# Value groups issued in twos and row maxima turned ahead of the searches: one change in a planner of two attentions

## The chip, the cores and the metric

The kernel runs on one core of one Trainium2 chip. The metric is the device time of one execution in microseconds. Its engines are TensorE (PE, with its weight loads as PEld), VectorE (DVE), ScalarE (ACT), GpSimd (POOL) and SyncE (SP), each with a queue that is worked off in order, and 16 DMA engines.

## The reference

The input x is 4 batches of 1024 tokens with 128 features. Six layers follow each other: a gated feed-forward with block-wise FP4 rounding, an attention with its own feed-forward, the FP4 feed-forward again, a linear layer with a low-rank part, a second attention, and the linear layer again. Both attentions have 16 heads; the second is causal, with queries and keys of 40 dimensions:

```python
# first attention
q = apply_rope(q); k = apply_rope(k); q = q * (1.0 / jnp.sqrt(jnp.float32(hd)))
attn = jax.nn.softmax(jnp.einsum('bhqd,bhkd->bhqk', q, k), axis=-1)
out = jnp.einsum('bhqk,bhkd->bhqd', attn, v)
...
# second attention
q = jnp.concatenate([q_content, q_rope], axis=-1)
k = jnp.concatenate([k_content, k_rope], axis=-1)
scores = jnp.einsum('bhqd,bhkd->bhqk', q, k) * scale
scores = jnp.where(causal[None, None], scores, jnp.float32(-jnp.inf))
attn = jax.nn.softmax(scores, axis=-1)
out = jnp.einsum('bhqk,bhkd->bhqd', attn, v)
```

## The kernel before, in words

The layers run as stages with a barrier between them. One function, `attention(a)`, emits both attentions. It works on 16 groups (a batch and 4 heads each), and each group is cut in two halves of 512 queries; i counts these 32 halves. For each half there are four kinds of work on PE:

- **F, a search** (`find`, line 1217): a bf16 product of 128 queries with up to 1024 keys, in pieces of at most 512 columns. DVE takes the maximum of each row (line 1296 in the first attention, line 1300 with the causal mask in the second). Two searches can be in PSUM at a time (FIND_SLOTS), 16 make up one half.
- **T, a turn** (`turn_rowmax`, line 1226): POOL negates and splits the 16 columns of row maxima of a half into three bf16 parts (lines 1173 to 1182); PE transposes them, ACT copies them out of PSUM (line 1315), one DMA stores them to DRAM (line 1099) and another loads them into the rows of the query tile (line 1107), so that the next product subtracts the maximum by itself.
- **S, a score** (`score`, lines 1241 and 1246): the product of 128 keys with up to 512 queries, transposed, for one head; ACT takes the exponential (line 1336). Three PSUM banks hold scores (SCORE_BANKS). The first score of a half waits for the row maxima and for the query and key parts. Four scores, one per head, are a group of keys: 8 groups in each half of the first attention; 4 or 8 in the second, where those that cross the diagonal are narrower (512, 384, 256, 128 columns).
- **V, a value group** (`pv`, line 1259): four fp32 products of the probabilities of one group with the values, each in its own 32 columns of the array. In the trace it is 8 matmuls (x8), as fp32 takes two. Four groups of probabilities have room (PROBS).

The order of this work on PE is written out by a planner, `plan()`, that steps through the work on the host with assumed durations. At each step it lists what is ready, takes a turn if one is ready, a value group if its group lies at least two behind and neither ACT nor DVE is about to run dry, and otherwise a score or a search. It assumes 90 ns for going into a value group from other work and 90 ns for coming back. Between two scores its order isn't kept exactly: `plan()` hands over four counts for each score, and the PE loop emits first the early searches, then the value groups, then the late searches, and then the turns.

In the second attention ACT issues the store and the load of the row maxima; in the first SP does. SP loads the query and key parts of the groups ahead, in the second attention one piece behind the first score of each key group. ACT's table for the exponential is loaded before the first exponential of each attention.

Of the kernel before, what the change touches and what calls it, by code (L numbers as in the profile page):

```python
# [20 lines left out]
ACT = mybir.ActivationFunctionType  # L21
# [9 lines left out]
HG = 4  # L31
# [52 lines left out]
def build(nc, t):  # L84
    ctx = ExitStack()
    with ctx:
# [5 lines left out]
        def sem(name):  # L92

            stage_sems.append(nc.alloc_semaphore(name=name))
            return stage_sems[-1]
# [21 lines left out]
        ident = sb("ident", [P, P])  # L117
# [17 lines left out]
        started = nc.alloc_semaphore(name="started")  # L135
# [746 lines left out]
        def attention(a):  # L882
# [6 lines left out]
            ph = phase()  # L889
# [12 lines left out]
            groups = [(i, kt) for i in range(NB) for kt in range(key_end(i % 2) // P)]  # L902
# [15 lines left out]
            def plan():  # L918

                early, valued, late, turned = [], [], [], []
                now = act = dve = 0.0
# [3 lines left out]
                last = None  # L927
                gap = ["F", 0]
                early_f = 0
                owed = None  # L930
                FAR = 1e15
                while u < UNITS or v < len(groups):
# [20 lines left out]
                    at_hand = [x for x, r in ready.items() if r <= when + 1]  # L953
                    hungry = "S" in at_hand and act - when < 1000 or "F" in at_hand and dve - when < 1000
                    if "T" in at_hand:
                        kind = "T"
                    elif "V" in at_hand and u // HG - v >= 2 and not hungry:
                        kind = "V"
                    elif "S" in at_hand and "F" in at_hand:
                        if a.strips == 2 and last in ("S", "F"):  # L960
                            kind = "F" if last == "S" else "S"
                        else:
                            kind = "S" if act < dve else "F"
                    else:
                        kind = "F" if "F" in at_hand else "S" if "S" in at_hand else "V"
# [31 lines left out]
                    elif kind == "T":  # L997
                        now = when + cost + 60
                        act = max(act, now + 210) + 260
                        free_at[(u + k) % SCORE_BANKS] = act + 60  # L1000
                        arrived[k] = act + 5500
                        k += 1
                    else:
# [3 lines left out]
                        if v + 1 == first_group[groups[v][0] + 1]:  # L1007
                            owed = groups[v][0]
                            if u == UNITS:
                                copied[owed] = now  # L1010
                        v += 1
                    last = kind
                early.append(early_f)
                valued.append(v)
                late.append(f)
                turned.append(k)
                return early, valued, late, turned

# [3 lines left out]

            early, valued, late, turned = plan()
            assert late[-1] == len(pieces) and valued[-1] == len(groups) and turned[-1] == NB
# [18 lines left out]
            with ExitStack() as local:  # L1043
# [30 lines left out]
                pv_done = sem(ph + "pv_done")  # L1074
                out_copied = sem(ph + "out_copied")
                out_stored = [sem(ph + f"out_stored{s}") for s in range(SLOTS)]
                pieces_of = [[(c, x, strip, *run) for x in range(2) for run in stretches([p[x] for p in products], a.longest)
# [32 lines left out]
                with nc.Block() as block:  # L1110
# [93 lines left out]
                    def _(pe):  # L1204
# [60 lines left out]
                        for u in range(UNITS + 1):  # L1265
# [3 lines left out]
                            while v < valued[u]:  # L1269
                                pv(v)  # L1270
                                v += 1
                            while f < late[u]:
                                find(f)
                                f += 1
                            while k < turned[u]:
                                turn_rowmax(k)
                                k += 1
                            if u == 0:
# [26 lines left out]
                    def _(act):  # L1305
# [5 lines left out]
                        def copy_turned(i):  # L1311
# [4 lines left out]
                                           big[0:3 * NFIND, score_bank(slot), 0:P // 2].bitcast(BF16)).then_inc(exp_done, 1)  # L1316

                        stored = loaded = 0
                        for u in range(UNITS):
# [596 lines left out]
```

## Time and profile before

| | |
|---|---|
| median of 3 runs | 2384.68 us (2384.66 to 2386.48) |
| the profiled execution | 2380.96 us, of which the span is 2378.8 us |
| PE busy | 1856.6 us (78%), 10773 matmuls |
| DVE busy | 1635.0 us (69%) |
| ACT busy | 1313.5 us (55%) |
| POOL busy | 434.8 us (18%) |
| first attention, from its first search to its last value group | 322.4 to 997.3 us |
| second attention, the same | 1635.0 to 2289.8 us |

The span runs from the first to the last instruction. Busy shares are means over stages that differ; the stretches of the two attentions are read by themselves. A matmul's busy time reaches beyond the start of the next one, so costs on PE are read from start to start.

### The profile page before, as it was taken

To read this page: it belongs to the slowest core of one execution; us is meant where nothing else is said; L and a number is where in the kernel's file an instruction comes from. 1 tells how busy PE (TensorE), PEld (TensorE's weight loads), DVE (VectorE), ACT (ScalarE), POOL (GpSimd) and SP (SyncE) were. 2 spreads that over 40 slices of the span, in tenths; PEclk is the share of its full clock that TensorE was granted. 3 is DMA by queue.
4 is the path that set the end of the run, shared out by engine and by line. 5 is a ranking of instruction groups with operands and counts; after the bars stand their busy time and mean duration, and the time that the engine had idled before them with its cause. 6 is when DMAs were issued, how large, how long until landed. Compare 5 with 4: busy or idle time off the path is not lost. (4 is left out here: it accounts for less than half of the span.)

```text
span 2378.8 us, 32621 instructions
## 1 busy us (share of the span) xinstructions
PE 1856.6 (78%) x10773; PEld 811.3 (34%) x10773; DVE 1635.0 (69%) x2675; ACT 1313.5 (55%) x2675; POOL 434.8 (18%) x559
## 2 busy tenths in 40 slices
PE   1673749999999999668475577773689999999974
PEld 0452302222222222136354452321234444444423
DVE  5885658999999999231797249994366666666613
ACT  1452517888888888624442524551346656566532
POOL 1002520000000000050000239992000000000002
PEclk9776959999999999969677568885889999999977
DMA  1000320101010100110000104444424333343121
GB/s 48 1 1 25 66 68 20 30 20 31 19 32 19 33 19 19 27 34 0 1 0 1 33 20 156 153 156 129 127 68 122 109 116 97 114 119 110 55 48 36
DMA packets 80716, 135.85 MB, mean 57 GB/s; under 512 B 16313, under 2 KB 65359, under 8 KB 72865
## 3 DMA queue, kind: packets, MB, share of 16 engines
q1 hardware_dynamic: 77900, 132.82, 19.4%
q8 instruction: 82, 1.34, 0.2%
q10 hardware_dynamic: 2656, 1.05, 0.2%
q14 instruction: 78, 0.63, 0.1%
HBM read 88.44 MB, written 45.38 MB: 56 GB/s over the span
## 5 line engine op out<-in xcount | busy, mean ns | idle before, releaser
L1336 ACT ACTIVATE p_probs<-banks 128x512 f32<-128x512 f32 (+3 forms) x1792 | 875.3, 554 | 321.2 <-PE banks L1241 309.7
L1241 PE MATMUL banks<-p_q,p_k 51*128 51x512 bf16 (+8 forms) x2560 | 709.6, 353 | 34.2 <-issue 18.9
L1296 DVE TENSOR_REDUCE p_rowmax<-banks 128x1 f32<-128x1024 f32 x512 | 602.3, 1220 | 55.6 <-PE banks L1217 41.9
L1217 PE MATMUL banks<-p_k,p_q 48*128 48x512 bf16 (+4 forms) x1792 | 527.4, 370 | 80.1 <-DMA p_k<-first_k_parts 30.7
L1300 DVE CUSTOM_DVE_ANT_0 p_masked_scores<-banks,p_unmasked 128x896 f32<-128x896 f32 (+7 forms) x512 | 381.1, 757 | 259.2 <-issue 205.5
L1259 PE MATMUL banks<-p_probs,p_v 128*32 128x512 f32 (+3 forms) x3584 | 433.1, 560 | 6.2 <-ACT p_outs L1309 5.4
L1241 PEld LDWEIGHTS banks<-p_q,p_k 51*128 51x128 bf16 (+2 forms) x2560 | 231.8, 97 | 524.2 <-ACT p_probs L1336 332.6
L1217 PEld LDWEIGHTS banks<-p_k,p_q 48*128 48x128 bf16 (+1 forms) x1792 | 130.1, 97 | 235.4 <-DVE p_rowmax L1296 70.8
L709 DVE TENSOR_TENSOR p_parts<-p_rest,p_parts 128x512 bf16<-128x512 f32 x96 | 134.5, 1401 | 21.6 <-ACT p_parts L729 19.3
L257 POOL TENSOR_TENSOR rstd<-var_eps,minus_half 128x8 f32<-128x8 f32 x28 | 45.9, 1639 | 539.5 <-DVE var_eps L235 539.5
L738 POOL TENSOR_TENSOR p_whole<-p_rot 128x512 f32<-128x512 f32 x80 | 128.2, 1603 | 68.3 <-DVE p_rot L703 38.4
L1175 POOL CAST p_rm_parts<-p_rowmax 128x16 bf16<-128x16 f32 x64 | 12.6, 196 | 612.8 <-DVE p_rowmax L1296 610.6
L746 POOL TENSOR_TENSOR p_rest<-p_whole,p_parts 128x512 f32<-128x512 f32 x96 | 123.8, 1296 | 0.6 <-ACT p_parts L725 0.6
L1259 PEld LDWEIGHTS banks<-p_probs,p_v 128*32 128x32 f32 x3584 | 73.8, 108 | 137.0 <-issue 84.8
L1246 PE MATMUL banks<-mask_kq,ident_bf 128*128 128x128 bf16 x512 | 111.2, 221 | 0.0
L599 PE MATMUL banks<-ident,p_h_u 128*128 128x128 f32 (+1 forms) x192 | 45.2, 426 | 80.2 <-DVE p_h_u L546 80.2
L1173 POOL TENSOR_SCALAR p_rowmax<-p_maxes 128x16 f32<-128x16 f32 x32 | 8.1, 252 | 541.5 <-DVE p_maxes L1300 541.5
L720 ACT CAST p_parts<-p_whole 128x512 bf16<-128x512 f32 x80 | 49.4, 618 | 96.5 <-POOL p_whole L738 96.5
L729 ACT CAST p_parts<-p_rest 128x512 bf16<-128x512 f32 x96 | 59.5, 620 | 50.0 <-POOL p_rest L746 50.0
L1315 ACT COPY p_rm_turned<-banks 48x128 bf16<-48x128 bf16 x64 | 16.5, 258 | 119.9 <-PE banks L1226 118.1
L1395 DVE RECIPROCAL p_inverse<-p_sums 64x512 f32<-64x512 f32 x4 | 13.1, 3316 | 81.9 <-DMA p_sums<-attention_out 81.9
L588 PE MATMUL banks<-gu_t,p_z_t 128*128 128x352 f32 x128 | 62.3, 575 | 8.2 <-ACT p_up L464 4.9
(192 smaller groups left out, 2018.7 us busy)
## 6 DMA issues: line engine op xcount, KB each, us to landing
p_q<-second_q_parts SPq DMA_DIRECT2D x96, 320.0 KB
p_k<-second_k_parts SPq DMA_DIRECT2D x96, 320.0 KB
second_k_parts<-p_parts SPq DMA_DIRECT2D x32, 384.0 KB, 2.5
second_q_parts<-p_parts SPq DMA_DIRECT2D x32, 384.0 KB, 2.5
attention_out<-p_outs SPq DMA_DIRECT2D x256, 18.0 KB
p_k<-first_k_parts SPq DMA_DIRECT2D x64, 64.0 KB
p_o_t<-attention_out SPq DMA_DIRECT2D x32, 128.0 KB
first_k_parts<-p_parts SPq DMA_DIRECT2D x32, 96.0 KB, 1.9
```

What stands on the lines that cost most here:

```text
L588: nc.tensor.matmul(bank(GATE + k % 2, FI), lhs, gu_t[:, 0:FI], start=True, stop=True)
L709: nc.vector.tensor_tensor(parts[:, s, 2, :], rest[:, s, :], parts[:, s, 1, :], ALU.subtract).then_inc(part2_done, 1)
L729: nc.scalar.copy(parts[:, s, 1, :], rest[:, s, :]).then_inc(part1_done, 1)
L738: nc.gpsimd.tensor_tensor(whole[:, s, :], rot[:, turn % TURNS, 0, :], rot[:, turn % TURNS, 1, :], ALU.add).then_inc(whole_added, 1)
L746: nc.gpsimd.tensor_tensor(rest[:, s, :], whole[:, s, :], parts[:, s, 0, :], ALU.subtract).then_inc(rest_done, 1)
L1217: last = nc.tensor.matmul(big[:, find_bank(i, n) + half, 0:w], operand(qe, s, 0, j, r, q0, q0 + P), operand(ke, s, 0, j, r, c0, c0 + w), s ...
L1241: last = nc.tensor.matmul(big[:, score_bank(slot), c0 - half * BANK:BANK], operand(ke, s, c, j, r, kt * P, (kt + 1) * P), operand(qe, s, c ...
L1246: nc.tensor.matmul(big[:, score_bank(slot), c0 - half * BANK:c0 - half * BANK + P], ident_bf[:], mask_kq[:], start=False, stop=False)
L1259: last = nc.tensor.matmul(big[32 * j:32 * j + 32, OUT, c0:BANK], vs[g % SLOTS][:, kt, j, :], probs[:, n % PROBS, j, c0:BANK], start=(kt == ...
L1296: nc.vector.tensor_reduce(rowmax[:, x, at:at + 1], src[:, 0:w], AX.X, ALU.max, negate=True).then_inc(found, FOUND)
L1300: nc.vector.tensor_tensor_reduce(masked_scores[:, find_no(i, n) % FIND_SLOTS, 0:w], src[:, 0:w], unmasked[:, S - w:S], 1.0, NEG, ALU.add, ...
L1336: nc.scalar.activation(probs[:, n % PROBS, heads[u % HG], c0:BANK], big[:, score_bank(slot), c0:BANK], ACT.Exp, scale=scale).then_inc(exp_ ...
```

## The change

Four edits. (1) In the causal attention the planner gets a condition `lone`: a value group isn't taken, after other work, before the exponentials of the group behind it are done as well; and a second rule takes a second value group straight behind the first. (2) `plan()` notes with each turn how many search pieces were issued before it (`turn_at`), and the PE loop emits a turn at that place among the late searches, in both attentions. (3) ACT does one exponential of a single element, and waits for it, at the start of each attention. (4) A semaphore for it.

```diff
+                paired_v = False
...
+                    lone = a.causal and last != "V" and v + 1 < len(groups) and exp_at.get((v + 2) * HG - 1, FAR) > when
                     if "T" in at_hand:
                         kind = "T"
-                    elif "V" in at_hand and u // HG - v >= 2 and not hungry:
+                    elif "V" in at_hand and u // HG - v >= 2 and not hungry and not lone:
+                        kind = "V"
+                    elif "V" in at_hand and a.causal and last == "V" and paired_v:
                         kind = "V"
...
                         arrived[k] = act + 5500
+                        turn_at.append(f)
                         k += 1
...
+                    paired_v = kind == "V" and last != "V"
                     last = kind
...
+                warmed = sem(ph + "warmed")
...
-                            while f < late[u]:
-                                find(f)
-                                f += 1
-                            while k < turned[u]:
-                                turn_rowmax(k)
-                                k += 1
+                            while f < late[u] or k < turned[u]:
+                                if k < turned[u] and f >= turn_at[k]:
+                                    turn_rowmax(k)
+                                    k += 1
+                                else:
+                                    find(f)
+                                    f += 1
...
+                        act.wait_ge(started, 1)
+                        nc.scalar.activation(outs[0:1, 0, 0:1], ident[0:1, 0:1], ACT.Exp).then_inc(warmed, 1)
+                        act.wait_ge(warmed, 1)
```

## Rows read from the trace of the kernel before

**Rows 1.** Window in the second attention: length, busy us of PE, PEld, DVE, ACT, POOL, PEclk, DMA.

```profile
2000.00:2040.00 40.00, 39.67 (x301) 17.61 (x300) 25.56 (x74) 24.44 (x56) 3.70 (x16) 1.00 0.32 105
```

**Rows 2.** Timeline of PE, second attention: start us, us, form, count, [idle before <-releaser].

```profile
1667.22 2.36 PE L1259 MATMUL banks<-p_probs,p_v 128*32 128x512 f32 x32
...
1999.05 0.85 PE L1259 MATMUL banks<-p_probs,p_v 128*32 128x384 f32 x8
1999.83 0.34 PE L1241 MATMUL banks<-p_q,p_k 120*128 120x384 bf16 x1
...
2006.40 1.71 PE L1259 MATMUL banks<-p_probs,p_v 128*32 128x512 f32 x16
2008.05 0.61 PE L1217 MATMUL banks<-p_k,p_q 120*128 120x512 bf16 x2
2008.49 0.60 PE L1241 MATMUL banks<-p_q,p_k 120*128 120x512 bf16 x2
...
2019.44 0.49 PE L1217 MATMUL banks<-p_k,p_q 120*128 120x512 bf16 x2
2019.86 1.07 PE L1259 MATMUL banks<-p_probs,p_v 128*32 128x512 f32 x8
2020.86 0.39 PE L1241 MATMUL banks<-p_q,p_k 120*128 120x512 bf16 x1
...
2289.25 0.86 PE L1259 MATMUL banks<-p_probs,p_v 128*32 128x256 f32 x16
```

**Rows 3.** Timeline of all engines at the start of the first attention.

```profile
343.73 0.22 POOL L1182 TENSOR_TENSOR p_rm_parts<-p_rm_rest,p_rm_parts 128x16 bf16<-128x16 f32 x1
344.17 2.17 PE L1217 MATMUL banks<-p_k,p_q 48*128 48x512 bf16 x4 [0.26 <-DVE p_rowmax L1296]
...
351.10 0.30 PE L1226 MATMUL banks<-ident_bf,p_rm_parts 128*48 128x128 bf16 x1
...
354.94 0.58 PE L1241 MATMUL banks<-p_q,p_k 51*128 51x512 bf16 x1 [3.53 <-issue]
```

**Rows 4.** Timeline of all engines at the start of the second attention.

```profile
1645.90 1.56 PE L1217 MATMUL banks<-p_k,p_q 120*128 120x512 bf16 x4 [0.18 <-DVE p_maxes L1300]
...
1646.21 0.22 POOL L1182 TENSOR_TENSOR p_rm_parts<-p_rm_rest,p_rm_parts 128x16 bf16<-128x16 f32 x1
...
1653.01 0.30 PE L1226 MATMUL banks<-ident_bf,p_rm_parts 128*48 128x128 bf16 x1
...
1655.92 1.28 ACT L1336 ACT_TABLE_LOAD   x1 [2.31 <-DMA rowmax_parts<-p_rm_turned]
1657.57 0.58 PE L1241 MATMUL banks<-p_q,p_k 120*128 120x512 bf16 x1 [4.25 <-issue]
```

**Rows 5.** Timeline of all engines around the third turn of the second attention.

```profile
1706.10 0.72 PE L1217 MATMUL banks<-p_k,p_q 120*128 120x512 bf16 x4
...
1707.57 0.50 PE L1217 MATMUL banks<-p_k,p_q 120*128 120x512 bf16 x2 [0.75 <-DVE p_maxes L1300]
...
1711.46 0.24 PE L1226 MATMUL banks<-ident_bf,p_rm_parts 128*48 128x128 bf16 x1
...
1715.81 0.71 ACTq L1107 DMA_DIRECT2D p_q<-rowmax_parts  x1
1718.17 0.58 PE L1241 MATMUL banks<-p_q,p_k 120*128 120x512 bf16 x1 [6.47 <-DMA p_q<-rowmax_parts]
```

**Rows 6.** DMA in the window 1703 to 1720, 40 slices of 0.425 us.

```profile
GB/s 116 308 231 154 154 116 116 154 116 116 173 289 231 231 328 231 212 289 251 154 116 135 135 74 63 40 23 0 2 0 0 0 0 17 12 0 0 0 0 0
```

**Rows 7.** Timeline around the fourth turn of the second attention.

```profile
1734.20 0.22 POOL L1182 TENSOR_TENSOR p_rm_parts<-p_rm_rest,p_rm_parts 128x16 bf16<-128x16 f32 x1
...
1734.45 0.69 PE L1217 MATMUL banks<-p_k,p_q 120*128 120x256 bf16 x2 [0.22 <-DVE p_maxes L1300]
...
1740.16 0.30 PE L1226 MATMUL banks<-ident_bf,p_rm_parts 128*48 128x128 bf16 x1
1744.59 1.86 PE L1241 MATMUL banks<-p_q,p_k 120*128 120x512 bf16 x4 [4.12 <-issue]
```

More of the change, by code:

```diff
@@ L918, in plan @@
             def plan():
-                early, valued, late, turned = [], [], [], []
+                early, valued, late, turned, turn_at = [], [], [], [], []
                 now = act = dve = 0.0
@@ L1016, in plan @@
                 turned.append(k)
-                return early, valued, late, turned
+                return early, valued, late, turned, turn_at
             def diagonals(n):
@@ L1021, in diagonals @@
                 return a.causal and kt * P >= (i % 2) * BANK
-            early, valued, late, turned = plan()
+            early, valued, late, turned, turn_at = plan()
             assert late[-1] == len(pieces) and valued[-1] == len(groups) and turned[-1] == NB
```

## The prediction

> **What bounds the kernel now.** I read first the busy shares in 40 slices, then windows of 40 us, then the timeline of the places that the diff touches. The change acts in the two attentions alone. The first is to be read at its start, the second in two parts. From 1760 to 2280 the second attention is bound by PE: each window looks like [rows 1], with PE busy 39.67 of 40 us at a granted clock of 1.00, DVE 25.56 and ACT 24.44. A microsecond taken off PE's queue there comes off the time, as long as DVE and ACT keep up. Before 1760 it is bound by latency: PE stands still for 4.25, 6.47 and 4.12 us before the first score of the halves 0, 2 and 3 [rows 4, 5, 7], each time because the row maxima are on their way from the turn through ACT and DRAM back to the query tile. The first attention has one such hole, 3.53 us, at its start [rows 3].
>
> **Turns placed earlier.** The planner of before, stepped through, says where it wanted each turn and where PE emits it, in search pieces issued. They differ much at four turns: the first of the first attention (wanted after piece 38, emitted after 48), and in the second attention turn 0 (22, emitted after 35), turn 2 (68, after 82) and turn 3 (102, after 111). At all others the two are at most two pieces apart, some 0.2 to 0.4 us, with other work queued meanwhile: I cost them at nothing. No value group has been planned before the turns 0, so `lone` can't move them; turns 2 and 3 may shift by a piece or two.
>
> What the move does is the same at each: today PE issues the searches, then the turn, then stands at the first score for the round trip while DVE has nothing left to do. Afterwards the round trip runs beside the searches. What is late next is either the round trip or the last of those searches, whichever ends later. The turn adds one wait on POOL's split ahead of searches, so I check that the split is done.
>
> - First attention. The row at 344.17 holds pieces 37 to 40, so the turn comes at about 345.1; POOL's split ended at 343.95 [rows 3]. Turn to score took 354.94 − 351.10 = 3.84 us, so the maxima are in by 348.9. The searches go on until 351.1, paced by DVE, and end last: the score starts at 351.1 instead of 354.94. Gain 3.8.
> - Second attention, turn 0. Pieces 21 to 24 start at 1645.90; the turn comes at about 1646.7, the split ended at 1646.43. The round trip of 4.56 ends at 1651.3, the searches at 1653.0: gain 4.5 [rows 4]. With a round trip as long as that of rows 5 (6.71) it would be 4.2.
> - Turn 3. The turn comes at about 1735.1 (the pieces 101 and 102 start at 1734.45; split done at 1734.42), the round trip of 4.43 ends at 1739.5, the searches at 1740.2: gain 4.4 [rows 7]; with 6.71, 2.8.
> - Turn 2. The turn comes right after the value groups, at 1706.10, 5.36 us before today's 1711.46 [rows 5]. With the same 6.71 the score would start at 1712.8: gain 5.4. But the DMA engines carry query and key parts until about 1714.5 (27 of the 40 slices that start at 1703 hold traffic, [rows 6]), and ACT could issue the load of the maxima only at 1715.81, after they had drained, though today's turn to score is 2 us longer than at turns 0 and 3. If the store counts as done only after that, the score starts at 1716.9 at the earliest (1714.5 and the 2.36 us from load to score): gain 0 to 1.3. I take 1, since the row at 1715.81 lies just behind the drained queue, and keep 5.4 as the other end.
>
> The Trainium skill bears on this one (DMA: Bandwidth & Descriptors, section on queues, rings and completion order): a DMA's semaphore write lands only after all earlier writes of the same DMA engine, across its queues. Rows 5 and 6 agree with it so far. By it turn 2 is worth at most 1.3 us, and the sum below is about 27; without it turn 2 is worth 5.4, and the sum about 32.
>
> Together the turns give 3.8 + 4.5 + 1 + 4.4 = 13.7 us. What moves in the queues: PE issues the same instructions; ACT's copy, store and load keep their place between the exponentials, and ACT is idle there; in the first attention SP has the store and the load next in its queue and nothing else to send.
>
> **Value groups in twos.** In the second attention the timeline of PE shows 192 groups in 168 stretches, from 1667.22 to 2289.25 [rows 2]: 150 alone, 14 of two, 2 of three, 2 of four. Price of a stretch: alone, a group of 512 columns takes 1.00 us from start to start (2019.86 to 2020.86) and one of 384 takes 0.78 (1999.05 to 1999.83); the two in one stretch take 1.65 (2006.40 to 2008.05). That is 0.13 for coming back to other work once less. Going in: two search pieces of 512 take 0.44 (2008.05 to 2008.49), by column a piece of 512 and one of 256 take 0.33; before a value group they took 0.42 (2019.44 to 2019.86): 0.09. So a stretch saved is worth 0.22 where the second group is narrower, somewhat less where both are 512; I take 0.20.
>
> How many go? In the steady part the planner takes a value group late, when four groups of probabilities are waiting and no score has room. The group behind it has then long had its exponentials, so `lone` holds nothing back and the second rule takes it at once. Each half has 4 or 8 groups, an even number, so pairs that start at a half's first group stay within it. I expect about 100 stretches: 68 fewer, 68 × 0.20 = 13.6 us. The bounds are 0 (the planner rarely pairs) and 72 × 0.22 = 16.
>
> The cover: a pair keeps PE for up to 2 us, in which ACT has at most three banks of scores and DVE two searches. Both run dry for some tenths, but they have 14 to 15 us of slack in each 40 [rows 1].
>
> **The exponential at the start** costs nothing and gives nothing: ACT is idle until the first turn in both attentions. The table load that it brings forward ended at 1657.20 in the second attention, before the first score at 1657.57 [rows 4], so it held up nothing. If it had been on the path it would be 1.28 us.
>
> **Sum.** 13.7 + 13.6 = 27.3 us. Against the profiled execution's own 2380.96 that is 2353.7; the median of the runs, 2384.68, is 3.7 above that execution, and against it the forecast is 2357.4 us.
>
> **Rivals.**
> 1. The pairs give back what they save: PE comes out of a pair with ACT and DVE dry and waits for the first of them, 0.2 us a pair, or the planner rarely pairs. For it: scores have three banks only. Against: the slack above. The turns alone are left: 2384.7 − 13.7 = 2371.
> 2. The same mechanism decides the sign: after the run of four groups at 1703.81 to 1706.10 PE issued four pieces and then stood for 0.75 us until DVE gave a search buffer back (1707.57, [rows 5]). At that price for 68 more pairs the loss is 51 us, the net 51 − 27 = 24 slower: 2408. It decides from 27.3 / 68 = 0.40 us for each pair. Against: DVE had been dry there because searches were kept behind four groups, twice the length of a pair, and the emitted order (value groups first, then late searches) wasn't the planned one; a planned pair has no searches behind it that belong ahead.
> 3. More than forecast: turn 2 gives 5.4, the clock stays up through the shortened holes, or emitted and planned order agree better with pairs: 2384.7 − 37 = 2348.
>
> **Chances.** Forecast (2350 to 2364) 0.55; rival 1 (2364 to 2380) 0.25; rival 3 (under 2350) 0.09; rival 2 slower than 2389.5: 0.06; a draw between it and the gains, 0.05. What this kernel's measurement can tell from no change is about 0.2%, 4.8 us. So faster 0.89, same 0.05, slower 0.06. The range that holds 8 in 10 goes from 2347 (turn 2 and the pairs at their upper bounds, and some of rival 3) to 2373 (rival 1 with turn 3 at its lower bound).
>
> **What would show it.** The turns: in the first attention a first score within 0.5 us of the last early search, the 4 us hole of PE gone; in the second the holes before the halves 0 and 3 under 1 us, that before half 2 still some 5 us. The pairs: about 100 stretches of line 1259, mostly x16, and from 1760 a steady part 13 us shorter at the same PE share. A PE wait on DVE or ACT behind each x16 would make rival 1 or 2 right. Wrong would be the forecast too if the maxima of later halves come late, which today end just ahead of their score.

## The result: 2.7% slower, and the profile after

The changed kernel takes 2447.54 us in the median of 4 runs (2446.0 to 2453.14), the kernel before 2384.67 us on the same chip. The ratio is 1.0269, its 95% interval 1.0249 to 1.0289: some 63 us slower where 27 us faster was forecast, and outside the range. The profiled execution took 2449.05 us with a span of 2447.2.

The loss has one place. From the first search to the last value group, the first attention went from 674.9 to 671.2 us and the second from 654.9 to 726.3. Within the second, everything up to the first score of half 7 takes 185.0 us (185.2 before); the steady part from there to the first score of half 27, ten times two halves, takes 444.8 us (374.8 before). That is 44.48 us for two halves in place of 37.48.

The window that answers to [rows 1], with the 520 us around it, from the changed kernel (us, then busy us of PE, PEld, DVE, ACT, POOL, then granted clock, DMA share, GB/s):

```profile
1760.00:2280.00 520.00, 453.58 (x3216) 209.69 (x3215) 282.95 (x758) 267.28 (x611) 30.95 (x132) 0.92 0.34 95
2000.00:2040.00 40.00, 35.02 (x267) 16.66 (x266) 22.70 (x60) 20.36 (x48) 2.58 (x11) 0.96 0.34 103
```

PE, busy 39.67 of 40 us before, now stands for 5 of 40, and no other engine has more to do. Its granted clock is no longer 1.00 throughout. So PE waits. The waits of the second attention say for what (engine and line, what it waited for, us in total, times, longest), first after, then before:

```profile
PE banks L1249 <- issue: 71.5, 16, 7.6
```

```profile
PE banks L1241 <- issue: 15.4, 4, 6.5
```

The four waits before stood ahead of the first scores of the halves 0, 1, 3 and 31; the one ahead of half 2 (6.47 us, [rows 5]) has another releaser and isn't in this line. Afterwards the halves 1, 2, 29 and 31 have one, and twelve are new: one ahead of the first score of every odd half from 5 to 27. From the start of PE's instruction ahead of the score to the score itself, of which up to 0.4 us are that instruction, they take 3.9 to 6.5 us; the holes of all runs below are given in this way. "Issue" as releaser means only that the profile shows no event for it. The timeline of PE, ACT and SP around half 15 shows what PE really waits for:

```profile
1982.58 0.58 ACT L1318 COPY p_outs<-banks 128x512 f32<-128x512 f32 x1
1983.18 1.34 SPq L1125 DMA_DIRECT2D attention_out<-p_outs  x4
1983.30 1.71 PE L1267 MATMUL banks<-p_probs,p_v 128*32 128x512 f32 x16
1984.57 1.07 SPq L1102 DMA_DIRECT2D p_q<-second_q_parts  x3
1984.94 0.24 PE L1234 MATMUL banks<-ident_bf,p_rm_parts 128*48 128x128 bf16 x1
1985.51 0.31 ACTq L1107 DMA_DIRECT2D rowmax_parts<-p_rm_turned  x1
1985.99 0.27 SPq L1102 DMA_DIRECT2D p_k<-second_k_parts  x1
...
1989.86 0.39 PE L1225 MATMUL banks<-p_k,p_q 120*128 120x512 bf16 x1 [0.28 <-DVE p_maxes L1309]
1993.37 0.71 ACTq L1115 DMA_DIRECT2D p_q<-rowmax_parts  x1
1995.73 1.01 PE L1249 MATMUL banks<-p_q,p_k 120*128 120x512 bf16 x2 [5.48 <-issue]
```

Read it from the bottom. The score at 1995.73 comes 2.36 us behind the load of its row maxima (1993.37). That load waits for the store of 1985.51, which takes 7.86 us. Just ahead of the store SP has issued query and key parts, 320 KB each: SP had them ready, but stood in its own queue at the output of half 13, which the copy-out at 1982.58 released. The traffic of the window 1980 to 2000 (slices of 0.5 us) ends with the slice that starts at 1992.5, right ahead of the load:

```profile
GB/s 0 0 0 0 0 0 0 25 45 45 33 164 157 197 147 164 164 295 229 281 118 101 170 230 197 66 0 16 0 23 2 0 0 0 0 0 0 45 62 41
```

In nine of the twelve halves it is the store that is late (6.4 to 8.0 us until the load is issued). In the halves 5 and 19 the store is through after 3.5 us, and the load back then takes 5.7 and 6.1 us to the score in place of 2.4; half 23 has some of both.

In the kernel before, an odd half of the steady part, here half 17, has the same burst, but in another order:

```profile
2002.55 0.24 PE L1226 MATMUL banks<-ident_bf,p_rm_parts 128*48 128x128 bf16 x1
2003.11 0.31 ACTq L1099 DMA_DIRECT2D rowmax_parts<-p_rm_turned  x1
2005.42 0.71 ACTq L1107 DMA_DIRECT2D p_q<-rowmax_parts  x1
2005.49 0.58 ACT L1309 COPY p_outs<-banks 128x512 f32<-128x512 f32 x1
2006.09 1.49 SPq L1117 DMA_DIRECT2D attention_out<-p_outs  x4
2007.64 1.06 SPq L1094 DMA_DIRECT2D p_q<-second_q_parts  x3
```

There the turn, the store and the load come first; the copy-out that lets SP go is next. The 2.31 us from store to load are the place of the load in ACT's queue, five scores behind the turn: they are 2.31 as well where later loads are left out (the turns alone without later loads, below). The pairs take the half's last value groups earlier, so the copy-out passes the turn (2.94 us behind it before, 2.36 ahead of it after, in the rows above), and they bring the turn from eight scores to five ahead of the first score of its half.

The last part of the price is the clock. The window right behind the hole, in the same columns, has a granted clock of 0.83:

```profile
1996.00:2006.00 10.00, 10.00 (x50) 3.72 (x48) 4.51 (x12) 5.97 (x12) 1.09 (x5) 0.83 0.26 74
```

In it two products of a score take 0.86 us from start to the next start (1996.96 to 1997.82), a little later 0.43 (1999.95 to 2000.38):

```profile
1996.96 1.06 PE L1249 MATMUL banks<-p_q,p_k 120*128 120x512 bf16 x2
1997.82 0.63 PE L1225 MATMUL banks<-p_k,p_q 120*128 120x512 bf16 x1
...
1999.95 0.59 PE L1249 MATMUL banks<-p_q,p_k 120*128 120x512 bf16 x2
2000.38 0.43 PE L1225 MATMUL banks<-p_k,p_q 120*128 120x512 bf16 x2
```

Set beside the run without later loads below, in which PE issues the same work in the same order at a granted clock of 1.00, two halves take 7.3 us longer (44.48 and 37.17). Of these, 5.0 are the longer hole ahead of the odd half (5.4 and 0.4 on average); the remaining 2.3 are PE's slower products.

### The profile page after: what moved, and what is told of

It reads as the page before. It is cut to its first block and busy times, and to the rows that moved or that the text cites. A ratio compares the mean times of both kernels' runs of the same rounds, so it can differ in the third digit from the quotient of the medians.

```text
span 2447.2 us, 32625 instructions
## 1 busy us (share of the span) xinstructions
PE 1875.6 (77%) x10773; PEld 836.7 (34%) x10773; DVE 1635.4 (67%) x2675; ACT 1313.8 (54%) x2677; POOL 434.6 (18%) x559
## 5 line engine op out<-in xcount | busy, mean ns | idle before, releaser
L1249 PE MATMUL banks<-p_q,p_k 51*128 51x512 bf16 (+8 forms) x2560 | 727.1, 362 | 77.1 <-issue 71.5
L1225 PE MATMUL banks<-p_k,p_q 48*128 48x512 bf16 (+4 forms) x1792 | 537.4, 376 | 84.2 <-DMA p_k<-second_k_parts 32.1
L1267 PE MATMUL banks<-p_probs,p_v 128*32 128x512 f32 (+3 forms) x3584 | 421.3, 558 | 7.8 <-ACT p_outs L1318 5.2
L1249 PEld LDWEIGHTS banks<-p_q,p_k 51*128 51x128 bf16 (+2 forms) x2560 | 237.0, 99 | 542.9 <-ACT p_probs L1348 276.4
L1267 PEld LDWEIGHTS banks<-p_probs,p_v 128*32 128x32 f32 x3584 | 80.7, 108 | 144.5 <-issue 91.3
```

Source lines behind the costliest of these rows:

```text
L1225: last = nc.tensor.matmul(big[:, find_bank(i, n) + half, 0:w], operand(qe, s, 0, j, r, q0, q0 + P), operand(ke, s, 0, j, r, c0, c0 + w), s ...
L1249: last = nc.tensor.matmul(big[:, score_bank(slot), c0 - half * BANK:BANK], operand(ke, s, c, j, r, kt * P, (kt + 1) * P), operand(qe, s, c ...
L1267: last = nc.tensor.matmul(big[32 * j:32 * j + 32, OUT, c0:BANK], vs[g % SLOTS][:, kt, j, :], probs[:, n % PROBS, j, c0:BANK], start=(kt == ...
```

## The experiments

Two numbers stand for each run: the median time, and where it helps the length of two halves in the steady part, a tenth of the time from the first score of half 7 to that of half 27 (37.48 us before, 44.48 after). Ratios are to runs of the kernel before on the same chip.

### Each edit alone

**Turns alone.** The kernel before with the second edit and nothing else.

```diff
+                        turn_at.append(f)
...
-                            while f < late[u]:
...
+                            while f < late[u] or k < turned[u]:
+                                if k < turned[u] and f >= turn_at[k]:
```

> The kernel before with the turns emitted at their planned place, without the pairs and without the early exponential. Theory A (the loss of the changed kernel comes from the stores of the row maxima that now stand behind the loads which SP sends after each even half's copy-out; that is brought about by the pairs): this part is a gain of 12 to 15 us, 2370 to 2373 us; first scores of the odd halves still 5.9 us after their turn. Rival B (turns placed earlier do the harm themselves, by interleaving with the searches): slower than 2385 us, with holes before the odd halves.

2366.17 us, ratio 0.9925 (0.9912 to 0.9939), 37.16 us for two halves. The turns are worth 18.1 us, more than the 12 to 15 of theory A, and 3.2 us of it lie in the steady part (37.48 to 37.16). Rival B is out.

**Pairs alone.** The kernel before with the planner's two rules for value groups; turns emitted behind the late searches as before.

```diff
+                    lone = a.causal and last != "V" and v + 1 < len(groups) and exp_at.get((v + 2) * HG - 1, FAR) > when
...
+                    elif "V" in at_hand and a.causal and last == "V" and paired_v:
```

> The changed kernel with its pairs alone: turns emitted behind the searches as before, no early exponential. Theory A: the holes before the odd halves stay or grow a little, 2455 to 2465 us (the changed kernel's 2447.5 and the 12 to 15 us of the turns). Rival B: the holes go, about 2372 us (2385 less 58 stretches at 0.2 us).

2468.27 us, ratio 1.0348 (1.0328 to 1.0368), 44.96 us for two halves, with holes of 4.6 to 6.5 us before the odd halves from 5 to 27, somewhat above what theory A expected; rival B is out here too. The loss belongs to the pairs, and is larger than that of the whole change by what the turns give.

**The early exponential alone.** The kernel before with the last edit of the change.

```diff
+                        act.wait_ge(started, 1)
+                        nc.scalar.activation(outs[0:1, 0, 0:1], ident[0:1, 0:1], ACT.Exp).then_inc(warmed, 1)
```

> The kernel before with the early exponential alone. The prediction gives it nothing either way: 2384 us, within 2 us of the kernel before. If the table load were on the path to the first score, 1.3 us less for each attention.

2383.93 against 2386.2 us, ratio 0.9992 (0.9981 to 1.0004): nothing.

### Are the loads the cause?

**No later loads.** The changed kernel, but the second attention loads query and key parts for its first three groups only.

```diff
-                                    if i // 2 + 2 < G:
+                                    if i // 2 + 2 < SLOTS:
                                         load(sp, i // 2 + 2, *load_pieces[n - start])
```

> The changed kernel without the query and key loads of the second attention's groups 3 to 15 (their scores are computed from the parts of the groups 0 to 2); the output copies stay. Theory A: as with the delayed loads, 2355 to 2368 us, and turn to first score about 5.3 us in every odd half from 5 on, as the changed kernel shows at half 29, where no load is left. Rival C: over 2410 us. Rival D: about 2447 us.

2362.96 us, ratio 0.9912 (0.9896 to 0.9929), 37.17 us for two halves. Turn to first score falls from 9.3 to 11.1 us to 5.0 to 5.2 in the odd halves from 7 on (6.5 in half 5): the loads make the holes, and the turn's place five scores ahead makes none by itself.

**Loads behind the maxima.** The changed kernel; SP waits for the odd half's maxima before the next even half's loads.

```diff
+                                        if i >= 4 and i % 2 == 0 and n == first_group[i]:
+                                            sp.wait_ge(rm_in[(i // 2) % SLOTS], (i // 2 // SLOTS * 2 + 2) * RM_LOADS * 16)
```

> The changed kernel, but from half 4 on SP begins the query and key loads of an even half only when the row maxima of the odd half behind it have landed; PE's order is untouched. Theory A: the store no longer waits, turn to first score of the odd halves falls from 9.3 to 11.1 us to 5 to 6 us, the granted clock of the windows from 1800 on goes from 0.91 back to 1.00, 2358 to 2368 us. Rival C (the pairs put the turn too late, so that a round trip of normal length is exposed): the holes shrink by less than half, over 2410 us. Rival D (PE comes dry out of the pairs): no change, about 2447 us.

2416.99 us, ratio 1.0141 (1.0119 to 1.0163): half right, and the time is far from the 2358 to 2368 of theory A. The odd halves are cured (turn to first score 5.0 to 5.1 us from half 7 on), but the delayed loads are now ahead of the even half's store, which takes 6.76 us to the load below and 2.68 without later loads. Its timeline, all engines:

```profile
1810.79 1.02 SPq L1102 DMA_DIRECT2D p_q<-second_q_parts  x3
...
1813.92 0.69 SPq L1102 DMA_DIRECT2D p_k<-second_k_parts  x2
...
1818.27 0.31 ACTq L1107 DMA_DIRECT2D rowmax_parts<-p_rm_turned  x1
...
1825.03 0.71 ACTq L1115 DMA_DIRECT2D p_q<-rowmax_parts  x1
1825.79 1.57 ACT L1350 ACTIVATE p_probs<-banks 128x512 f32<-128x512 f32 x3 [4.27 <-DMA rowmax_parts<-p_rm_turned]
1826.44 0.61 PE L1251 MATMUL banks<-p_q,p_k 120*128 120x512 bf16 x1 [3.65 <-ACT p_probs L1350]
```

The even half's first score is still far off (1839.19), so a late load would do no harm by itself. But ACT issues it in its queue between the exponentials, and waits there for the store: 4.27 us without an exponential, then no free bank for PE's scores.

**Output sent behind the loads.** The changed kernel; SP issues the next loads first, then the output that waits for the copy-out, so that the loads are no longer bunched.

```diff
-                            if i:
+                            if i and not a.causal:
                                 send_out(i - 1)
...
                                         load(sp, i // 2 + 2, *load_pieces[n - start])
+                            if i and a.causal:
+                                send_out(i - 1)
```

> The changed kernel, but SP sends a half's output only after it has issued the next loads of query and key parts; the pairs and the earlier turns stay. Theory A (the loads are held back behind the copy-out, come as a burst just ahead of the odd half's turn, and its store of row maxima lands only behind them): the loads go out one by one as their group is given free, the store has at most two of them ahead of it, the PE holes before the odd halves shrink from some 5.2 us to 0.5 to 2.5, and the time comes to 2360 to 2385 us. Theory B (the holes come from the turn being planned five scores ahead of the first score of its half instead of eight, whatever SP does): the holes stay at 4.7 to 6.5 us and the time at 2440 to 2450. Theory C (it is the count of loads in flight and not when they start): the holes move to other halves as they did when the loads were put behind the maxima, 2410 to 2430.

2381.69 us, ratio 0.9984 (0.9970 to 0.9998), 38.67 us for two halves. The mechanism is confirmed, near the upper end of what was expected: the loads go out one by one, the holes shrink to 0.9 to 2.2 us from half 7 on. What is left shows in one half, SP, ACT and PE:

```profile
1996.56 0.31 ACTq L1107 DMA_DIRECT2D rowmax_parts<-p_rm_turned  x1
1997.04 0.27 SPq L1102 DMA_DIRECT2D p_k<-second_k_parts  x1
...
1998.65 0.73 ACTq L1115 DMA_DIRECT2D p_q<-rowmax_parts  x1
...
2002.75 0.90 PE L1251 MATMUL banks<-p_q,p_k 120*128 120x512 bf16 x2 [1.79 <-issue]
```

One load slips in between the store and the load of the maxima, which then takes 4.10 us to the score instead of 2.36.

**The same order without pairs.**

> The turns alone (no pairs, no early exponential), and SP sends a half's output after the next loads of query and key parts. Theory A: with lone value groups the store of the maxima already goes ahead of the burst, so there is no hole to take away; only the third turn, whose store waits behind loads (10.98 us from turn to first score with the turns alone), may change. 2360 to 2368 us, against 2366.2 for the turns alone. If earlier loads now lie ahead of stores that were free before, the holes before odd halves come back in part and it is slower than 2370: then the order of SP's queue is no remedy but a trade.

2372.48 us, ratio 0.9946 (0.9930 to 0.9963), some 5 us more than the turns alone by the ratios. Of the two cases named it is the second: turn to first score is 6.8 to 8.1 us in the odd halves, 5.94 with the turns alone. In nine of the twelve odd halves from 5 to 27 the store is as quick as before (2.31 us to the load); it is the load of the maxima that now runs among the others, 4.0 to 4.9 us to the score in place of 3.07. SP's order is a trade, not a gain.

**The one load held.** The run with the output behind the loads and the pairs, with the load that slips in held until the odd half's maxima have landed.

```diff
                                     if i // 2 + 2 < G:
+                                        if i >= 4 and i % 2 == 0 and n == first_group[i + 1] - 1:
+                                            sp.wait_ge(rm_in[(i // 2) % SLOTS], (i // 2 // SLOTS * 2 + 2) * RM_LOADS * 16)
                                         load(sp, i // 2 + 2, *load_pieces[n - start])
```

> The changed kernel with a half's output sent after the next loads, as in the run at 2381.69 us, and the one load that goes out between the store of an odd half's maxima and their load back waits until they have landed (from the third group of heads on). If that load is what holds the maxima now (4.1 us from the load's issue to the first score, 2.4 to 3.1 without later loads): turn to first score falls from 5.4 to 6.8 us to about 5.1, the holes of 0.9 to 2.2 us before odd halves to some 0.5, and the time to 2366 to 2372 us. If the turn is merely planned too late, the holes stay and so does the time, 2379 to 2384.

2363.85 us, ratio 0.9914 (0.9901 to 0.9928), a little below the range expected, 37.17 us for two halves, turn to first score 5.0 to 5.2 us in the odd halves from 7 on. With all the loads made, the kernel with the pairs now does as well as with the later loads left out (2362.96 us, 37.17). It differs from the changed kernel in nothing but when SP issues its outputs and loads, so their order alone made the 84 us between the two. It is still no faster than the turns alone (37.16).

### What are the pairs worth where no load is in the way?

**Turns alone, no later loads**, beside the changed kernel with the same loads left out:

> The turns alone, and the second attention loads query and key parts for its first three groups only: the later groups compute their scores from those, so that work is left out of the load and the output isn't the reference's. It stands beside the changed kernel with the same loads left out (2362.96 us) and tells what the pairs are worth where no load is in the way. If the pairs are worth 0.20 us for each of some 65 stretches, as the prediction had it: 2375 to 2377. If they give nearly all of it back to waits for DVE and ACT behind the pairs: 2362 to 2367. The loads themselves cost the turns alone nothing (their stores go ahead of the burst), so 2366 is the middle.

2363.18 us, ratio 0.9903 (0.9884 to 0.9922), 37.05 us for two halves, against 2362.96 and 37.17 with pairs. The pairs are worth nothing that can be told here, not 13.6 us. Six more runs ask why; all leave out the same loads.

**Half of DVE's work**, with pairs and without.

```diff
-masked_scores[:, find_no(i, n) % FIND_SLOTS, 0:w], src[:, 0:w], unmasked[:, S - w:S]
+masked_scores[:, find_no(i, n) % FIND_SLOTS, 0:w // 2], src[:, 0:w // 2], unmasked[:, S - w:S - w + w // 2]
```

> The changed kernel without later query and key loads, and in the second attention DVE reads the first half of each search's columns only (so the maxima are not the true ones; the exponentials take an eighth of the scale to stay finite; the output isn't the reference's). It stands beside the next run. Theory D (a pair saves PE some 0.7 us in every two halves, and PE gives it back waiting for DVE, whose searches are what PE has left around a pair): with DVE out of the way the waits ahead of searches and scores, 1.68 us of 37.17 in two halves, shrink to 0.5 or less, 2340 to 2350 us, and 7 to 12 us below the next run. Rival E (a stretch saved is worth nothing to PE): the two runs are equal within 2 us.

> The turns alone without later query and key loads, with DVE reading the first half of each search's columns in the second attention, as in the run before this one (the output isn't the reference's). Its waits are 0.79 us of 37.05 in two halves with whole searches. Theory D: it gains less than the pairs do, 2350 to 2358 us. Rival E: equal to the run with the pairs within 2 us.

2358.27 us with pairs (ratio 0.9886, 0.9871 to 0.9902), 2354.71 without (0.9874, 0.9859 to 0.9890). Theory D falls: the pairs' steady part doesn't move at all (37.17 us), that of the turns alone goes to 36.54. Rival E's equality doesn't come either, as the pairs are now some 3 us behind by the ratios, with intervals that overlap.

**No round trip for the odd halves' maxima**, with pairs and without.

```diff
+                def left_out(i):
+                    return a.causal and i >= 6 and i % 2 == 1
...
                 def store_rowmax(e, i):
+                    if left_out(i):
+                        return
...
                 def load_rowmax(e, i):
+                    if left_out(i):
+                        return
```

> The changed kernel without later query and key loads, and from the fourth group of heads on the odd halves' maxima are neither stored nor loaded back: their scores use the rows that an earlier group left in the query tile, and wait for no maxima (an eighth of the scale in the second attention's exponentials, so that they stay finite; the output isn't the reference's). Turn, copy, searches and reductions stay. Theory F (with pairs the odd half's turn comes so late before its first score that the round trip of 5.0 us is the bound there, and eats what the pairs save): the period of two halves falls from 37.17 to 35.3 to 36.2 us and the time from 2363 to 2345 to 2353. If the pairs are worth nothing for another reason, it stays above 2359.

> The turns alone with the same loads, stores and maxima left out. Theory F: here PE is busy from the turn to the first score (5.94 us, with 0.22 us ahead of the score), so the round trip isn't the bound and nothing is gained: period 36.8 to 37.1 us, time 2360 to 2364, which leaves the pairs 8 to 15 us ahead of it. Otherwise the two are equal within 3 us.

2356.40 us with pairs (ratio 0.9883, 0.9867 to 0.9900) and 36.82 us for two halves; 2361.03 without (0.9903, 0.9887 to 0.9920) and 36.90. The direction is theory F's, the size (0.35 us) about a third of the least that it gave; the turns alone came out as expected.

**Both left out.**

> The changed kernel without later query and key loads, with half of each search's columns read by DVE and without the round trip of the later odd halves' maxima (the three omissions of the runs before; the output isn't the reference's). Theory G (behind the odd half's turn two limits stand beside each other, the round trip of 5.0 us and searches as filler that DVE paces; taking one away leaves the other): with both gone the period of two halves falls from 37.17 us to 35.8 to 36.4, below the 36.82 and the 37.17 of one alone, and the time to 2342 to 2351 us. If a third thing eats the saving, it stays at 36.7 or more, 2354 to 2357.

> The turns alone with the same three things left out. Theory G: the two gains of one alone add up, 0.51 and 0.15 us, period 36.3 to 36.5 us, 2351 to 2355 us, and the pairs are then 2 to 10 us ahead of it. If the pairs' price list is wrong as such, they are equal or behind.

2349.48 us with pairs (ratio 0.9849, 0.9832 to 0.9865), 2348.39 without (0.9856, 0.9839 to 0.9870). Us for two halves:

| without later loads | turns alone | with pairs |
|---|---|---|
| whole | 37.05 | 37.17 |
| half of DVE's searches | 36.54 | 37.17 |
| no round trip of odd halves | 36.90 | 36.82 |
| both left out | 36.48 | 36.42 |

Theory G holds for what the two omissions do together: with pairs, they give 0.75 us, where one alone gives 0 or 0.35 (36.42 us, at the upper end of what was expected). The traces agree: with half of the searches the time by which searches follow each other too late between an odd half's turn and its first score falls from 0.78 to 0.58 us in two halves, and the wait ahead of that score grows from 0.42 to 0.86. But with both gone the pairs are still not ahead, by period 0.06 us and by time none, where 2 to 10 us were expected. Windows of 500 us, in the same columns as above, first with pairs, then the turns alone, both with both left out:

```profile
1760.00:2260.00 500.00, 492.75 (x3767) 235.88 (x3764) 191.52 (x832) 308.55 (x721) 33.82 (x147) 1.00 0.03 6
```

```profile
1760.00:2260.00 500.00, 497.92 (x3756) 220.97 (x3753) 190.15 (x820) 311.51 (x719) 33.59 (x142) 1.00 0.03 6
```

PE stands still for 7.25 us with pairs and 2.08 without. Added up from the starts of PE's instructions, the four stretches saved in two halves are worth 0.53 us within value groups and, at the prediction's price, 4 × 0.09 on the way in, 0.89 together; the time by which PE's other instructions exceed their own length grows from 0.24 to 1.12, by 0.88. Most of that, 0.57, lies between a search and the next one on the way from an odd half's turn to its first score: 0.58 us with pairs, 0.01 without. The timeline of PE shows where, between an odd half's turn and its first score; first with pairs:

```profile
1837.79 0.24 PE L1244 MATMUL banks<-ident_bf,p_rm_parts 128*48 128x128 bf16 x1
...
1840.03 0.49 PE L1235 MATMUL banks<-p_k,p_q 120*128 120x384 bf16 x2
1840.56 0.42 PE L1277 MATMUL banks<-p_probs,p_v 128*32 128x128 f32 x8
1840.91 0.61 PE L1235 MATMUL banks<-p_k,p_q 120*128 120x384 bf16 x2
1841.81 0.39 PE L1235 MATMUL banks<-p_k,p_q 120*128 120x512 bf16 x1 [0.28 <-DVE p_maxes L1319]
```

and without:

```profile
1868.12 0.24 PE L1237 MATMUL banks<-ident_bf,p_rm_parts 128*48 128x128 bf16 x1
...
1870.01 0.43 PE L1270 MATMUL banks<-p_probs,p_v 128*32 128x128 f32 x8
1870.55 0.33 PE L1228 MATMUL banks<-p_k,p_q 120*128 120x384 bf16 x1
1870.89 0.33 PE L1228 MATMUL banks<-p_k,p_q 120*128 120x384 bf16 x1
1871.43 0.34 PE L1228 MATMUL banks<-p_k,p_q 120*128 120x384 bf16 x1
```

Without pairs scores and value groups stand between the searches. With pairs the scores and value groups that were left run out before the maxima are in, and PE issues five searches with only one short value group among them: the fifth waits until DVE gives one of the two search buffers back, although DVE does half its work. That these waits balance the saving to within 0.12 us for two halves in three of the four pairs of runs, and outweigh it by 0.63 with half of the searches alone, is read from the sums; what sets the balance was not tried further.

### The third hole

**The third group's loads behind half 2's maxima**, in the kernel with the turns alone; these loads went out together with the second group's.

```diff
+                                    if 2 <= i and i // 2 + 2 < G:
...
+                                if i == 1:
+                                    sp.wait_ge(rm_in[1], RM_LOADS * 16)
+                                    for piece in load_pieces:
+                                        load(sp, 2, *piece)
```

> The turns alone, and the query and key parts of the third group of heads are loaded only when the maxima of half 2 have landed; today they go out with those of the second group ahead of that half's turn. If the store of half 2's maxima waits for those loads alone, its turn to first score falls from 10.98 to 5.7 to 6.7 us and the time to 2361 to 2363 us. If the loads then come late for the searches of half 4, these wait, and it is 2366 or more. If the round trip at half 2 is long for another reason, it stays at 2366.

2361.1 us, ratio 0.9895 (0.9880 to 0.9910). Turn 2 with the turns alone, then here:

```profile
1703.50 0.24 PE L1227 MATMUL banks<-ident_bf,p_rm_parts 128*48 128x128 bf16 x1
1704.06 0.31 ACTq L1100 DMA_DIRECT2D rowmax_parts<-p_rm_turned  x1
1711.77 0.71 ACTq L1108 DMA_DIRECT2D p_q<-rowmax_parts  x1
1714.48 0.58 PE L1242 MATMUL banks<-p_q,p_k 120*128 120x512 bf16 x1 [5.38 <-DMA p_q<-rowmax_parts]
```

```profile
1699.31 0.24 PE L1231 MATMUL banks<-ident_bf,p_rm_parts 128*48 128x128 bf16 x1
1699.87 0.31 ACTq L1100 DMA_DIRECT2D rowmax_parts<-p_rm_turned  x1
1701.30 0.71 ACTq L1108 DMA_DIRECT2D p_q<-rowmax_parts  x1
1705.30 0.63 PE L1246 MATMUL banks<-p_q,p_k 120*128 120x512 bf16 x1
```

Store to load falls from 7.71 to 1.43 us and the hole is gone (5.71 to 0.32 us), so the loads alone held it. The hole ahead of half 1 shrinks as well, from 6.87 to 4.47 us. The next turn pays for part: its store now has the moved loads ahead of it, and a hole of 3.40 us stands ahead of half 3 where 0.40 was.

**The same loads in two parts**, behind the maxima of halves 2 and 3, with the turns alone and with the pairs as in the run with one load held.

```diff
-                                    for piece in load_pieces:
+                                    for piece in load_pieces[:len(pieces_of[0])]:
...
+                            if a.causal and i == 3:
+                                sp.wait_ge(rm_in[1], 2 * RM_LOADS * 16)
+                                for piece in load_pieces[len(pieces_of[0]):]:
+                                    load(sp, 2, *piece)
```

> The turns alone; the parts of the third group of heads that the searches need are loaded when the maxima of half 2 have landed, and the rest when those of half 3 have. In the run with all of them behind half 2 (2361.1 us) the store at turn 3 lay behind them: 5.96 us from turn to load and a hole of 3.40. If that is so, turn 3 falls back to some 2.9 us and a hole under 1, and the time is 2357 to 2360 us; if the rest of the loads then delays turn 4's store, PE stands there instead and it is 2361 again.

> The changed kernel with the output sent after the loads and one load held (2363.85 us), and the third group's loads split in the same way. Turn 2 and turn 3 give what they give with the turns alone, 4 to 8 us: 2356 to 2360 us. By theory F the pairs add nothing to it, so it is equal to the run before this one within 3 us.

2361.64 us without pairs (ratio 0.9901, 0.9885 to 0.9918) and 2358.04 with (0.9892, 0.9876 to 0.9909): equal within their intervals, and to the run before. With the turns alone the second of the two cases came: turn 3 keeps its hole (3.04 us), and turn 4's load is 7.86 us behind its turn; this is read from an execution of 2370.94 us, the longest of the four. Four kernels lie between 2358 and 2364 us, all faster than both kernels of the change; the simplest that beats both is the turns alone.

## Why the prediction was wrong, step by step

**Turns: right, and a little small.** With the turns alone, the whole gave 18.1 us where 13.7 were summed; 3.2 us of it came in the steady part, where the prediction had costed the earlier turns at nothing. The first attention's first score comes at 350.87, right behind the last early search, in the changed kernel:

```profile
344.98 0.30 PE L1234 MATMUL banks<-ident_bf,p_rm_parts 128*48 128x128 bf16 x1
...
350.05 1.03 PE L1225 MATMUL banks<-p_k,p_q 48*128 48x512 bf16 x2 [0.16 <-DVE p_rowmax L1305]
350.87 0.63 PE L1249 MATMUL banks<-p_q,p_k 51*128 51x512 bf16 x1
```

The hole of [rows 3] is gone, and the attention is 3.75 us shorter, where 3.8 were forecast. In the second attention, with the turns alone, the stretch from the first search to the first score fell by 4.7 us (4.5 forecast), the one up to half 3's first score by 3.7 more (4.4), and that up to half 2's by 1.1 (1). For turn 2 the choice between the ends 0 and 5.4 was settled by moving the loads: 1.1 with them in the way, while without them the 5.7 us hole goes. By the Trainium skill (DMA: Bandwidth & Descriptors, section on queues, rings and completion order) a DMA's semaphore write lands only behind the earlier writes of the same DMA engine. The stores shown here agree with it: 7.86 us until the load could go, right when the traffic of four loads of 320 KB had ended, and 1.43 with none. The runs don't tell whether the store's data or only its semaphore came late. One hole is missing in the prediction's list: PE also stood 6.54 us ahead of half 1's first score, and 7.61 in the changed kernel.

**"At all others ... I cost them at nothing": the step that failed.** It looked at how far the planned turn lay from the emitted one in the planner of before. With pairs the plan itself is another: the odd half's turn comes closer to its first score, and the copy-out of the odd half before comes ahead of it. The prediction saw the rule of the DMA engines at turn 2 and priced it there; it didn't ask at which other turns the store would meet the same loads. [Rows 5, 6] showed one store behind the tail of that traffic, 4.35 us from turn to load; behind all of it the same takes 8.43 (1984.94 to 1993.37), and 12 odd halves have such loads. Ten of the twelve holes lie in the steady part: 50 us of longer holes and 23 of slower products, of which the earlier turns give back 3, are its 70 us. The sentence at its end, that it would be wrong if the maxima of later halves came late, named the event, and no chance was given to it.

**The cover of the pairs.** The working looked for slack on ACT and DVE and found it; in the mean over 40 us both still had it. What the pairs moved was a release: the last value group of a half releases ACT's copy-out, this SP's output, this SP's queued loads. SP's queue was named for the first attention only.

**What the pairs save.** The count was near (110 stretches, 77 of two and 31 alone, where about 100 were expected), and so was the price: 0.89 us for the four stretches saved in two halves is 0.22 each (0.17 with DVE's searches whole). The net of 13.6 us was wrong: with the loads out of the way nothing is left that can be told (2362.96 against 2363.18 us). That is rival 1's outcome, by a like mechanism, though its place isn't behind each pair but between the odd half's turn and first score, where lone value groups and scores had kept the searches apart.

**The exponential** is worth nothing, as said.

**Rival 2** had the sign, but not the mechanism: PE doesn't wait for DVE behind the pairs at 0.75 us each. The holes are at 12 places, 5.3 us each.

## What to carry to other kernels

Where work is reordered on the bottleneck engine, follow what each moved instruction releases, through the other queues, to its last transfer: here a value group taken earlier let bulk loads pass a 12 KB store on which the next scores hung. A rule found at one place of the timeline is to be asked at every place where the same queues meet. And work that is worth little by itself, put between two kinds of other work, can be what keeps the second kind from waiting; count what it separates before gathering it.

## What the runs showed of the hardware that was not expected

- Whether a store of 12 KB goes ahead of a burst of four 320 KB loads or among it decides over 2.31 or 7.86 us until the load that waits for it is issued; with no other transfer near, it was 1.43. A single load of 320 KB between the store and the load back cost 1.7 us.
- A wait for a DMA that another engine had issued stood in the profile of PE as "issue"; only the timeline of ACT's and SP's queues told what it was.
- Behind a hole of 5.5 us in which PE stood still the granted clock was 0.83 in the next 10 us, and up to about 1999.5 the products took twice their later time, the lower of the two levels, 1.2 GHz in place of 2.4.
